# Token 0's softmax maxima: from two TensorE hops to a round trip through DRAM

## The diff under test

The partial maxima are stored to a DRAM tensor of 32 by 4 numbers (head, quarter), and four transfers read it back, each to the 32 partitions of one quarter, so that every partition has the four maxima of its head. VectorE then reduces four numbers per partition and scales. Both TensorE products, the row reduction and their semaphores go. SyncE waits for the maxima in its order of transfers, between the loading of the gate and that of later rows. `global_shift` moves behind the normalising of the next batch and the picking of its modulation and keys.

```diff
+    tops = nc.dram_tensor("tops_between", (PAD, QUARTERS), F32).ap()
...
-        g_top = sb("g_top", [1, P])
+        g_tops = sb("g_tops", [P, QUARTERS])
+        g_top = sb("g_top", [P, 1])
...
-            return 4 * b + k
+            return 2 * b + k
...
+            def spread_tops(b):
+                sp.wait_ge(g_max_ready, b + 1)
+                sp.dma_start(tops.rearrange("h (q a) -> q h a", a=1), g_max[:], allow_slow_non_contiguous=True).then_inc(g_tops_stored, 16)
+                sp.wait_ge(g_tops_stored, 16 * (b + 1))
+                for t in range(QUARTERS):
+                    sp.dma_start(g_tops[PAD * t:PAD * (t + 1), :], tops).then_inc(g_tops_loaded, 16)
...
             load_rows(0, 0)
+            spread_tops(0)
             sp.wait_ge(gates_ready, 1)
...
+                if known_below(b, NB - 1):
+                    spread_tops(b + 1)
                 if known_below(b, NB - 3):
                     sp.wait_ge(xn_ready[0], b + 3)
                     load_x_ln(b + 3, 0)
...
-            def global_hop(b):
-                pe.wait_ge(g_max_ready, b + 1)
-                if positive(small_use(b, 0)):
-                    pe.wait_ge(small_free, small_use(b, 0))
-                nc.tensor.matmul(small[0:1, 0:P], g_max[:], ident[:], start=True, stop=True).then_inc(small_full, 1)
-            def global_hop_back(b):
-                pe.wait_ge(small_free, small_use(b, HOP))
-                nc.tensor.matmul(small[:, P:P + 1], g_top[:], ones[0:1, 0:1], start=True, stop=True).then_inc(small_full, 1)
             def global_turn(b):
                 pe.wait_ge(g_exp_done, b + 1)
-                pe.wait_ge(small_free, small_use(b, HOP_BACK))
+                if positive(small_use(b, 0)):
+                    pe.wait_ge(small_free, small_use(b, 0))
...
             def global_exp(b, par):
-                act.wait_ge(small_free, small_use(b, HOP_BACK))
+                act.wait_ge(g_shift_ready, b + 1)
...
+                if positive(b):
+                    dve.wait_ge(g_tops_stored, 16 * b)
                 nc.vector.reduce_max(g_max[:], g_score[:], AX).then_inc(g_max_ready, 1)
-            def global_top(b):
-                dve.wait_ge(small_full, small_use(b, HOP))
-                by_head = small[0:1, 0:P].rearrange("a (t h) -> a h t", h=PAD)
-                nc.vector.reduce_max(g_top[:].rearrange("a (r h) -> a r h", h=PAD),
-                                     by_head.unsqueeze(1).broadcast_to([1, QUARTERS, PAD, QUARTERS]),
-                                     AX).then_inc(small_free, 1)
             def global_shift(b):
-                dve.wait_ge(small_full, small_use(b, HOP_BACK))
-                nc.vector.tensor_scalar_mul(g_shift[:], small[:, P:P + 1], -SCALE).then_inc(small_free, 1)
+                dve.wait_ge(g_tops_loaded, 16 * QUARTERS * (b + 1))
+                nc.vector.reduce_max(g_top[:], g_tops[:], AX).then_inc(g_top_ready, 1)
+                dve.wait_ge(g_top_ready, b + 1)
+                nc.vector.tensor_scalar_mul(g_shift[:], g_top[:], -SCALE).then_inc(g_shift_ready, 1)
...
-                if cur:
-                    global_shift(b)
                 if cur and known_from(b, 1):
                     shift_scores(b, 0)
                 if nxt:
                     normalise(b + 1, 1 - par, 1)
                     pick_modulation(b + 1, 1 - par)
                     pick_keys(b + 1, 1 - par)
                 if cur:
+                    global_shift(b)
                     invert_sums(b, 0)
...
-                if nxt:
-                    global_top(b + 1)
```

More of the change, by code:

```diff
@@ L118, in adaln_block @@
         phase_a(nc, psum, ident, modt, neg_half, x_pair, h_full, h_hi, h_lo, first, last_rows, ffn, x1_stored, x_in_loaded,
-                x, wq, bq, wk, bk, wv, bv, wo, bo, w1, w1t, b1, w2t, b2, ct, wmod, wkt, ident_in, hmask_in, gates, x1)
+                x, wq, bq, wk, bk, wv, bv, wo, bo, w1, w1t, b1, w2t, b2, ct, wmod, wkt, ident_in, hmask_in, gates, tops, x1)
         phase_b(nc, psum, ident, modt, neg_half, x_pair, h_full, h_hi, h_lo, first, last_rows, ffn, x1_stored, x_in_loaded, gates, x1, out)
@@ L192, in phase_a @@
 def phase_a(nc, psum, ident, modt, neg_half, x_pair, h_full, h_hi, h_lo, first, last_rows, ffn, x1_stored, x_in_loaded,
-            x, wq, bq, wk, bk, wv, bv, wo, bo, w1, w1t, b1, w2t, b2, ct, wmod, wkt, ident_in, hmask_in, gates, x1):
+            x, wq, bq, wk, bk, wv, bv, wo, bo, w1, w1t, b1, w2t, b2, ct, wmod, wkt, ident_in, hmask_in, gates, tops, x1):
     with ExitStack() as ctx:
@@ L342, in phase_a @@
         g_max_ready = sem("g_max_ready")
+        g_tops_stored = sem("g_tops_stored")
+        g_tops_loaded = sem("g_tops_loaded")
+        g_top_ready = sem("g_top_ready")
+        g_shift_ready = sem("g_shift_ready")
         g_exp_done = sem("g_exp_done")
@@ L355, in phase_a @@
         G_TURNED, G_QUERIED, G_DIRECTED, G_SUMMED, G_VALUED, G_PROJECTED = range(1, 7)
-        HOP, HOP_BACK, TURN, MIX = range(1, 5)
+        TURN, MIX = range(1, 3)
         WIN_STORES, REST_STORES = 2, 3
@@ L613, in global_scores, with global_turn @@
                 done.then_inc(stage_full, 1)
-            def global_hop(b):
-                pe.wait_ge(g_max_ready, b + 1)
+            def global_turn(b):
+                pe.wait_ge(g_exp_done, b + 1)
                 if positive(small_use(b, 0)):
                     pe.wait_ge(small_free, small_use(b, 0))
-                nc.tensor.matmul(small[0:1, 0:P], g_max[:], ident[:], start=True, stop=True).then_inc(small_full, 1)
-            def global_hop_back(b):
-                pe.wait_ge(small_free, small_use(b, HOP))
-                nc.tensor.matmul(small[:, P:P + 1], g_top[:], ones[0:1, 0:1], start=True, stop=True).then_inc(small_full, 1)
-            def global_turn(b):
-                pe.wait_ge(g_exp_done, b + 1)
-                pe.wait_ge(small_free, small_use(b, HOP_BACK))
                 for u in range(2):
@@ L756, in iteration @@
                     project_v(b, 0)
-                if isinstance(b, int) and b == 0:
-                    global_hop(0)
                 if cur:
                     project_v(b, 1)
-                if isinstance(b, int) and b == 0:
-                    global_hop_back(0)
                 if cur:
@@ L811, in iteration @@
                     scores(b + 1, 0)
-                    global_hop(b + 1)
                 if prev and cur:
@@ L816, in iteration @@
                     project(b + 1, "Q1", WQ, 1)
-                    global_hop_back(b + 1)
                 if last:
@@ L1460, in _ @@
                                            ALU.mult).then_inc(gates_ready, 1)
-            global_top(0)
             statistics(1, 1)
```

## The program it belongs to

```python
mod = (silu(c) @ wmod).reshape(8, 6, 1, 256)             # sa, ca, ga, sb, cb, gb
h = layernorm(x) * (1 + ca) + sa                         # x: (8, 1024, 256)
q, k, v = (h @ W + b, split into 16 heads of 16)
# token 0 attends to all 1024 tokens
gp = softmax(einsum('bghd,bshd->bhgs', q[:, :1], k) / 4) # one row of 1024 per batch and head
gctx = einsum('bhgs,bshd->bghd', gp, v)
# the other tokens attend within windows of 64, one window every 128
ctx = windows(softmax(qw @ kw / 4) @ vw)                 # tokens of no window get 0
x = x + ga * (concat(gctx, ctx) @ Wo + bo)
h = layernorm(x) * (1 + cb) + sb
x = x + gb * (gelu(h @ binarize(w1).T + b1) @ binarize(w2).T + b2)
```

## Where the time went without the edit

| | |
|---|---|
| time, median of 3 runs | 567.12 us (563.93 to 569.69) |
| profiled execution | 565.98 us, span 563.9 us |
| busy TensorE / VectorE / ScalarE / GpSimd | 92% / 79% / 66% / 52% |
| granted TensorE clock, mean | 0.981 |
| one attention iteration (from one `g_max` to the next) | 155.01 to 185.26 us of the span |
| VectorE's wait ahead of `g_top` for the first hop, batch 0 | 1.6 us |
| issues on the queue of SyncE in that iteration | 160.70 to 175.10 us, then none until 190.93 us |

### Its profile

How to read it: one execution, slowest core, us unless ns; L and a number is a source line. 1 busy time by engine, 2 the same in 40 slices (tenths; PEclk the granted TensorE clock), 3 DMA queues, 4 the chain that set the end, 5 groups by cost and what they waited for, 6 DMA issues and landing times. The chain is left out here.

```text
span 563.9 us, 14331 instructions
## 1 busy us (share of the span) xinstructions
PE 518.1 (92%) x5104; PEld 440.0 (78%) x5104; DVE 448.1 (79%) x1058; ACT 371.4 (66%) x588; POOL 291.9 (52%) x267
## 2 busy tenths in 40 slices
PE   3796999899999989998759799999999999999997
PEld 3674777778786867877647689999998989999996
DVE  5569698989898997887958987788778887788762
ACT  1456787868687777876335666767776666767750
POOL 3105244554647444453455655766676665766643
PEclk9997999999999989999898999999999999999999
DMA  9623094635344350515133312122222122122112
GB/s 215 177 56 86 2 311 122 167 70 144 88 114 118 90 145 3 149 50 126 35 88 92 85 37 86 61 71 84 84 84 64 57 84 84 56 74 84 38 37 76
DMA packets 52192, 52.07 MB, mean 92 GB/s; under 512 B 3608, under 2 KB 51376, under 8 KB 52152
## 3 DMA queue, kind: packets, MB, share of 16 engines
q1 hardware_dynamic: 49800, 50.06, 31.2%
q10 hardware_dynamic: 2352, 1.47, 1.2%
HBM read 34.72 MB, written 16.79 MB: 91 GB/s over the span
## 5 line engine op out<-in xcount | busy, mean ns | idle before, releaser
L1738 PE MATMUL bank<-signs,act_hi 128*128 128x256 f32 x512 | 123.9, 281 | 0.6 <-DVE act_lo L1835 0.4
L1738 PE MATMUL bank<-signs,act_lo 128*128 128x256 f32 x512 | 123.8, 281 | 0.0
L1779 ACT ACTIVATE bank<-bank,ffn_small 128x512 f32<-128x512 f32 x128 | 94.9, 753 | 41.5 <-PE bank L1715 41.5
L1835 DVE TENSOR_TENSOR act_lo<-bank,act_hi 128x512 fp32r<-128x512 f32 x128 | 86.8, 690 | 22.7 <-ACT bank L1779 20.5
L1738 PEld LDWEIGHTS bank<-signs,act_hi 128*128 128x128 f32 x512 | 96.4, 188 | 3.8 <-DVE act_lo L1835 1.2
L1738 PEld LDWEIGHTS bank<-signs,act_lo 128*128 128x128 f32 x512 | 96.4, 188 | 2.6
L1777 ACT ACTIVATE act_hi<-bank,ffn_small 128x512 fp32r<-128x512 f32 x64 | 50.0, 782 | 34.5 <-PE bank L1715 34.5
L1917 POOL TENSOR_TENSOR y<-y,y_tmp 128x256 f32<-128x256 f32 x64 | 47.3, 739 | 33.2 <-DVE y_tmp L1852 33.2
L1833 DVE CAST act_hi<-bank 128x512 fp32r<-128x512 f32 x64 | 43.8, 684 | 23.7 <-ACT bank L1779 23.7
L1715 PE MATMUL bank<-h_hi,signs 128*128 128x512 f32 x128 | 53.2, 416 | 5.2 <-PEq L194 4.7
L1076 DVE TENSOR_REDUCE row_sum<-prob 128x16 f32<-128x1024 f32 x32 | 38.9, 1215 | 20.2 <-ACT prob L918 19.8
(11 more groups left out here) (191 smaller groups left out, 1261.7 us busy)
## 6 DMA issues: line engine op xcount, KB each, us to landing
x_pair<-x_between SPq DMA_DIRECT2D x16, 512.0 KB, 3.9
out<-y SPq DMA_DIRECT2D x15, 512.0 KB, 3.0
x_pair<-in_x SPq DMA_DIRECT2D x24, 256.0 KB, 4.0
x_win<-in_x SPq DMA_DIRECT2D x16, 256.0 KB, 4.0
x_between<-x_win SPq DMA_DIRECT2D x16, 256.0 KB
x_rest<-in_x SPq DMA_DIRECT2D x8, 256.0 KB
x_between<-x_rest SPq DMA_DIRECT2D x8, 256.0 KB
f_gate_now<-gates_between SPq DMA_DIRECT2D x16, 128.0 KB, 3.7
```

The costliest lines, as they stand in the source:

```text
L1738: done = nc.tensor.matmul(result[t % 2][:, 0:E], a[:, par, f, t * P:(t + 1) * P], w2_sign[:, f, :], start=f == 0 and a is act_hi, stop=f = ...
L1779: nc.scalar.activation(bank, bank, ACT.Gelu, scale=alpha1[:, f:f + 1], bias=bias1[:, f:f + 1]).then_inc(gelu_done, 1)
L1835: nc.vector.tensor_tensor(act_lo[:, par, f, :], bank, act_hi[:, par, f, :].bitcast(F32), ALU.subtract).then_inc(act_lo_ready, 1)
```

## Measured

New time over old: 1.0666, so slower.

The kernel after the change takes 603.85 us (602.87 to 606.6) against 566.31 us before: the ratio is 1.0666, with a 95% interval of 1.0598 to 1.0734. The change costs 37.5 us.

A forecast was written before the change was run, and what follows sets the result against it. VectorE was taken to lead the attention phase. Saving 0.46 us and adding about 0.3 nets 0.16 us a batch, 1.3 in all; with about half of batch 0's 1.6 us, roughly 2 us less: 565.0 us, range 560.5 to 569.0.

The forecast's parts named there:

- The room for the round trip: From the end of the partial maxima to the shift's new place: 9.4 us of trip fits in 10.8 us.
- two landings at 3.9 us: Round trip through DRAM: store and loads each land in 3.9 us, tiny transfers perhaps sooner than the gate's 128 KB.
- four issues of 0.4 us: SyncE's queue in the round trip: four issues at an estimated 0.4 us each, part of the 9.4 us.
- The way to the other side: Late 4-byte store: trips 2 us longer, VectorE stalls 1 to 2 us a batch, end near 575 us; slower by over 1%: 0.09.
- Who sets the pace, and what the removal is worth: Attention phase: VectorE leads, TensorE waits for it; net 0.16 us a batch, with batch 0 roughly 2 us saved.
- the two TensorE products of at most 6.1 us: Removed from TensorE: 0.76 us a batch, 6.1 us over eight as upper bound, mostly becoming a longer wait for VectorE.
- VectorE's two new steps: Behind the picks on VectorE: a tiny reduction and a dependent scaling, added cost about 0.3 us together a batch.
- the 1.6 us for which VectorE waited ahead of the old row reduction: Placed in batch 0: this wait goes with the row reduction, and about half of it counts as saved.

## Looking back

### Why the prediction was wrong

The prediction was 565.0 us, from 560.5 to 569.0, with a chance of 0.09 for slower by over 1%; the kernel took 603.85 us, against 566.31 before.

The main cause: the 128 partial maxima are stored as single numbers of 4 bytes side by side in 512 bytes of DRAM, and such a store landed 8.1 to 9.7 us after its issue in the eight batches, where 3.9 us had been reckoned. With the same 128 numbers 512 bytes apart in DRAM, read back from there, and all else left as in the change, the store took 2.0 us and the kernel 566.04 us instead of 603.85.

**The room for the round trip: wrong, the step that failed.** The prediction reckoned two landings at 3.9 us, taken from the load of the 128 KB gate, and four issues of 0.4 us, 9.4 us in all within the 10.8 us that the kernel gives from the end of the partial maxima to the place where VectorE now makes the shift. The issues were right (1.72 us for four). The loads landed in 3.1 us (median). The store of 512 bytes was taken to land no later than the gate, perhaps sooner; it took over twice as long, and the trip came to 12.6 us in a batch of the middle. A load of rows said nothing about a store of single numbers. The number of bytes was not the price: 64 KB in rows of 512 bytes, stored from the same place of the program, took 1.5 us.

The Trainium skill, "DMA: Bandwidth & Descriptors", section "Anatomy of one DMA — SWDGE (gpsimd) path", puts most of a transfer's fixed cost of about 2 us (given for transfers issued by GpSimd) into the confirmation that the last byte has landed. The trace agrees on where the time lies: in a batch of the middle the store's packets were over within 1.7 us of its issue, and the signal that it had landed came 6.8 us after them. The rest of that rule, a variable part of bytes over bandwidth, would give 512 bytes about 2 us in all, an estimate from that page of the Trainium skill. For the numbers spread out the runs measured 1.4 to 2.0 us; for 128 of them side by side 7.4 to 9.7 us, and there the measurement decides.

**The way to the other side: right in kind, too small.** The prediction named a late landing of the 4-byte store as the strongest way to lose, at 2 us a trip, a stall of 1 to 2 us a batch and an end near 575 us. The store alone was later than the 3.9 us reckoned by 4.2 to 5.8 us. VectorE waited 27.8 us for the numbers in the eight batches, 2.2 to 6.9 us each. Two things came on top that the prediction did not count. First, TensorE stood idle for 1.7 and 1.9 us behind VectorE's wait, was then granted the lower level of its clock (0.50, 1.2 GHz), and its products with `w_o` took 3.7 us instead of 2.0 in that batch of the middle, which made VectorE wait once more, for 1.8 us. Over the whole kernel VectorE's waits for these products grew from 2.7 us to 17.2 us. Second, SyncE stands in its wait for the store and sends nothing else. The round trip added to the kernel before, with nobody using its numbers, cost 8.1 us (575.28 against 567.20 us), while rows of x and the gates of the first batches came late. That these 8.1 us are part of the 37.5 us is not shown: in the kernel after the change, VectorE waited for rows of x only 1.4 us longer than before.

**Who sets the pace, and what the removal is worth: right as far as it was tested.** The prediction held that VectorE leads, that the two TensorE products of at most 6.1 us would mostly turn into waiting, and that about 2 us would be saved. With the store's price taken away by the addresses alone, the kernel takes 0.996 of the time before (0.9931 to 0.9988), which is 2.3 us less by that ratio and 1.2 us by the medians, and a batch of the middle takes 29.96 us instead of 30.25, while TensorE's wait for the subtraction of the window maxima grew from 0.55 to 1.36 us. VectorE's two new steps, the reduction of four numbers and its scaling, take 0.25 us (0.3 us was reckoned). One reading was wrong: the 1.6 us for which VectorE waited ahead of the old row reduction, of which half was counted as saved, belong to the last batch and not to batch 0, as the kernel before shows:

```profile
251.21 0.68 DVE L1155 TENSOR_REDUCE g_top<-bank 1x128 f32<-1x512 f32 x1 [1.65 <-PE bank L620]
```

With the other addresses, some batches differ from those before by far more than that one, in both directions (33.32 us against 31.63, and 31.24 against 34.07), so the small terms are not confirmed one by one. Some 38 us lie between the change as it was made and the same change with other addresses (603.85 and 566.04 us).

**Left open.** The stores were measured in this kernel only. At a distance of 16 bytes the price is gone (1.4 us against 7.8 us at 4 bytes and 3.4 us at 8). A stretch of 512 bytes is not the price by itself: a store of 32 numbers 16 bytes apart within it landed in 1.34 us. Why numbers closer than that are slow, and whether it is how near they lie or how many of them share a stretch, stays open. The longer waits for the products with `w_o` are read from the trace over the whole kernel; that the lower clock causes them was read in one batch only, and not isolated by a run.

### What to carry to other kernels

Cost a transfer by its form: take the landing of a store of single numbers from a row of such a store, and if none exists, measure one at a quiet place before building on it; a load of long rows is no stand-in. Where small values must be stored one by one, spread them (16 bytes apart was enough for the store here; the kernel itself was timed with 512), and let the reader pay the strided load, which took 2.1 us to land. A wait put into the order of the queue that sends everything else has a price of its own, even when nobody needs what is waited for (8.1 us here). To put it behind the transfers that are needed first is worth trying; no run here did.

### What the runs showed of the hardware

- A store of 128 numbers of 4 bytes landed after 7.8, 3.4 and 1.4 us at distances of 4, 8 and 16 bytes; beyond, to 512 bytes, after 1.4 to 1.6 us. I had expected the limit at 64 bytes.
- A store of 32 such numbers, 16 bytes apart within 512 bytes, landed after 1.34 us; four of them into the same 512 bytes, issued one after another without waiting, were over after 6.5 us.
- A store of 64 KB in rows of 512 bytes (1.53 us) landed over five times sooner than 512 bytes of single numbers (7.88 us, in the order of the partitions).
- In the change's store all packets were over 6.8 us before the store counted as landed: the busy share of the transfer engines shows nothing of such a price, only the wait for its landing does.
- Four loads of 32 short rows landed after 3.1 us (median) where they read the 512 bytes just stored number by number, and after 1.6 us where they read rows of x; loads of single numbers 512 bytes apart, just stored as well, landed after 2.1 us. What makes the difference was not tried.
